# Causal attention's scores as plain fp32 products of 16 rows, with products of ones between TensorE's work

## The chip, the cores and the metric

The kernel runs on one core of a Trainium2 chip. The metric is the time of one execution on the device, in microseconds; 662.87 us is the median of three runs of the kernel before (662.45 to 664.56).

## The reference, cut to what matters

Two decoder layers on x of 4 sequences, 256 tokens and 256 channels: linear attention, a graph attention over the context and a ternary feed-forward network, then causal attention, latent cross-attention and a mixture of experts, each added to x and normalised. The change is in the causal attention (16 heads of 16 channels):

```python
q, k, v = (proj(Wq), proj(Wk), proj(Wv))
...
q = q * cos + rotate_half(q) * sin
k = k * cos + rotate_half(k) * sin
scores = jnp.einsum('bhqd,bhkd->bhqk', q, k) / math.sqrt(HD)
causal = jnp.triu(jnp.ones((S, S), bool), k=1)
scores = jnp.where(causal, -jnp.inf, scores)
attn = jax.nn.softmax(scores, axis=-1)
out = jnp.einsum('bhqk,bhkd->bhqd', attn, v)
out = out.transpose(0, 2, 1, 3).reshape(B, S, H)
return jnp.einsum('bsh,oh->bso', out, Wo)
```

## The kernel before

It is written for the five engines by hand: each has its own program, in which the order of the instructions is fixed, and semaphores hold an instruction until another engine has reached a count. TensorE's helper `claim(b)` waits until whoever read PSUM bank b last is done with it, and notes who will read it next. The stages follow one another, a (linear attention), b (graph attention), c (feed-forward), d (causal attention), e (latent attention), then the experts; the end of a stage is interleaved with the start of the next.

Stage d works on tiles of 128 tokens and on steps of two heads. For each of the 8 tiles T, TensorE projects queries and keys (`queries_keys`, two products of 512 columns) and values (`values`). VectorE applies the rotary embedding (`rotate`: a product with cosines, two with sines, a sum) and writes 512 floats a token to `roped`. ScalarE's `rounded` makes two copies of the result rounded to fp32r, each channel in two of four slots, and VectorE's `rest` writes what the rounding left into the other two, so that 64 rows of a head hold high and low parts and one product of 64 rows in fp32r sums the pairs. That is 2048 floats a token, 16 transposes of 128 by 128 in four rounds (`turn_heads`, banks 6 and 7), and four moves of 512 columns by ScalarE (`move_heads`) to `qkt`.

The 32 steps k = 8 b + i (four sequences b, eight pairs of heads i) are pipelined. In step k TensorE issues `scores(k + 1)`: for two heads u and two row tiles s a product of 64 rows and 256 columns, the heads on rows 0 to 63 and 64 to 127 of the array and in two of the banks 0 to 2. Each bank comes free with VectorE's masked row minimum (`d_max`, line 1651, which reads 128 columns for s = 0 and 256 for s = 1). ScalarE takes the exponentials (line 1193), VectorE the reciprocals (line 1665), GpSimd scales the rows (line 1952, `d_norm`), TensorE transposes them in `turn(k - 2)` (three transposes a head, banks 3 and 4, line 360), VectorE and ScalarE move one head each (lines 1671 and 976), and every second step `mix` multiplies by the values into bank 5 (line 732). Into the steps of a sequence the preparation of the next is laid: projections in i = 0 and 7, values in i = 2, head turning in i = 3 to 6, rotations in VectorE's i = 0 and 1, and `out_pieces` (line 379) of the sequence before.

Step 32 begins stage e: its step 0 issues `scores(0)` (line 816, pairs of 64-row fp32r products), `scores(1)`, and from `LATENTS` the queries (1, 0) by `latent_queries` (line 800, bank 7). That bank comes free when VectorE has written the rest of query 7 (line 1594), which follows ScalarE's rounded copy of it; ScalarE takes this copy after the exponentials of `scores(0)` (line 1215).

Near the end of stage b, the dictionary `FOLDS` lays the products that fold weights of the latent attention (line 646 for those of kind "c") into numbered steps, 64 and 65 being the last; TensorE has the turning of the graph attention (line 360) and `gat_mix` (line 530) around them, then the transposes of the normalised X (line 1360) for the feed-forward network.

At the very start TensorE waits for the constants and for the first weights, and then projects (`project_queries`, line 392).

`A0`, `A1` and `RD` are regions of SBUF over which the stages lay their tiles; the trace calls them A and RD.

Of the kernel before, what the change touches and what calls it, by code (L numbers as in the profile page):

```python
# [30 lines left out]
F32R = mybir.dt.float32r  # L31
# [53 lines left out]
def build_decoder(nc, x, x_t, ctx_rows, ctx_t, wa, gat_w0, gat_w1, gat_a, gat_b, ffn1, ffn3, ffn2,  # L85
# [3 lines left out]
    with ctx:  # L89
# [110 lines left out]
        roped = carve(Q0, 1024, 2, 512)  # L200
        rp = [carve(A0, 4096, 2048), carve(A0, 6144, 2048)] + [carve(A1, 5120 + 2048 * (T % 2), 2048) for T in range(2, TILES)]
        pd, ns_d = carve(A1, 9216, 6, 384), carve(A1, 11520, 3, 384)
        qkt, atd, ptd = carve(RD, 0, 32, S), carve(E1, 0, 4, S), carve(E1, 1024, 8, 384)
# [51 lines left out]
        d_zero, d_hi, d_lo, d_rec, d_norm = sem("d_zero"), sem("d_hi"), sem("d_lo"), sem("d_rec"), sem("d_norm")  # L255
# [93 lines left out]
        def _(pe):  # L349
# [328 lines left out]
            def turn_heads(T, i):  # L678

                if i == 0:  # L680
                    pe.wait_ge(d_hi, T + 1)
                    pe.wait_ge(d_lo, T + 1)
                ps = claim(6 + i % 2, (d_qkt, 4 * T + i + 1))
                at = 8 * (i % 2) + 4 * (i // 2)
                for c in range(4):
                    last = transpose(ps[:, c * P:(c + 1) * P], rp[T][:, (at + c) * P:(at + c + 1) * P])
                last.then_inc(rp_ps, 1)

            def stage_d():

                fold_outputs()
                for T in range(2):
                    for i in range(4):
# [3 lines left out]
                def scores(m):  # L697
# [4 lines left out]
                    if h % 8 == 0:  # L702
                        pe.wait_ge(d_qkt, 4 * (2 * b + 1) + 2 + h // 4)
# [40 lines left out]
                for k in range(DP * B + 5):  # L744
                    b, i = k // DP, k % DP
                    T = 2 * b + 2
                    if k + 1 < DP * B:
                        scores(k + 1)
                    if T < TILES:
# [4 lines left out]
                        if 3 <= i < 7:  # L754
                            turn_heads(T + i // 5, 2 * ((i + 1) % 2))
# [1344 lines left out]
```

## Time and profile before

| what | before |
|---|---|
| median of three runs | 662.87 us |
| the profiled execution's own time | 662.46 us |
| its span, first to last instruction | 660.6 us |
| mean granted TensorE clock | 0.971 |
| TensorE, VectorE, ScalarE, GpSimd busy | 596.9, 477.9, 401.5, 289.5 us |

Times in the trace are counted from the first instruction, and 1.9 us of the execution lie around the span. PE is TensorE's matrix products, PEld its weight loads, DVE VectorE, ACT ScalarE, POOL GpSimd. A product's duration holds the modelled way out of the array, so rows of TensorE overlap by some 0.1 to 0.2 us; what a burst costs is read from its start to the start of the next. A plain fp32 product stands in the trace as two instructions, an fp32r product or a transpose as one.

### The profile page before, as it was taken

Reading aid. Unit: us, or ns where it says so; the run is one execution under the profiler, and the core shown is the slowest. Engines: PE = TensorE matmul, PEld = TensorE weight load, DVE = VectorE, ACT = ScalarE, POOL = GpSimd, SP = SyncE. Lnnn points to the kernel's source line nnn. Section 1 sums busy time; section 2 is a strip of 40 time slices with the busy share of each in tenths; the row PEclk is TensorE's granted clock in tenths of the full one; section 3 lists DMA queues with packets and bytes.
Section 4 is the critical chain, followed back from the end, with each engine's and each line's share of the span. In section 5 each row is a group of like instructions: output and inputs, shape, how many; then the busy total and the mean of one; then the engine's idle time right before and its main releaser. Section 6 shows DMA issues by size and latency. Waiting matters only on the chain.

```text
span 660.6 us, 13403 instructions
## 1 busy us (share of the span) xinstructions
PE 596.9 (90%) x4374; PEld 476.9 (72%) x4374; DVE 477.9 (72%) x1492; ACT 401.5 (61%) x1192; POOL 289.5 (44%) x484
## 2 busy tenths in 40 slices
PE   6998879999889997879888799999999999999994
PEld 2676657878667675555767677887777888888883
DVE  2788998777958768696786787878786775555556
ACT  2387788979943558897985546655555654333221
POOL 1626676757732004463974744443463224221002
PEclk9999789999989998999989899999999999999997
DMA  8700003411040032000000000000001111000001
GB/s 243 256 2 2 1 2 89 159 42 65 1 160 1 0 111 82 0 2 1 1 2 1 3 1 1 2 1 1 3 1 49 49 49 49 0 1 1 1 0 64
DMA packets 7689, 24.82 MB, mean 38 GB/s; under 512 B 2141, under 2 KB 3101, under 8 KB 7005
## 3 DMA queue, kind: packets, MB, share of 16 engines
q1 hardware_dynamic: 7621, 23.97, 11.1%
q8 instruction: 36, 0.59, 0.4%
q14 instruction: 32, 0.26, 0.1%
HBM read 22.92 MB, written 1.05 MB: 36 GB/s over the span
## 4 chain that ended last, share of the span: by engine, by line
PE 61%; DVE 18%; ACT 12%; issue 7%; POOL 1%; DMA 1%; DVEq 0%; POOLq 0%; SPq 0%; ACTq 0%
PE bank L913 13%; PE bank L360 9%; PE bank L926 6%; PE bank L840 4%; PE bank L800 3%; PE bank L816 3%; DVE A L1463 3%; ACT A L1193 3%; PE bank L856 3%; DVE A L1472 2%; PE bank L401 2%; PE bank L667 2%; PE bank L585 2%; ACT A L1059 2%; DVE stat L1333 1%
## 5 line engine op out<-in xcount | busy, mean ns | idle before, releaser
L360 PE MATMUL bank<-ident,A 128*128 128x128 f32 x864 | 125.4, 284 | 20.6 <-POOL A L1929 8.2
L360 PEld LDWEIGHTS bank<-ident,A 128*128 128x128 f32 x864 | 100.4, 146 | 39.8 <-POOL A L1929 15.4
L1929 POOL TENSOR_SCALAR A<-A 128x256 f32<-128x256 f32 x128 | 82.8, 658 | 46.8 <-DVE A L1454 45.6
L1215 ACT ACTIVATE A<-bank,A 128x256 f32<-128x256 f32 x128 | 58.9, 472 | 52.4 <-DVE A L1705 52.3
L1952 POOL TENSOR_SCALAR A<-A 128x256 f32<-128x256 f32 x128 | 59.0, 479 | 70.6 <-DVE A L1699 70.3
L1952 POOL TENSOR_SCALAR A<-A,sum_d 128x128 f32<-128x128 f32 (+1 forms) x128 | 58.7, 476 | 52.6 <-DVE sum_d L1665 52.5
L913 PE MATMUL bank<-RF 128*128 128x512 f32 x288 | 67.7, 390 | 0.0
L1059 ACT ACTIVATE A<-A 128x256 f32<-128x256 f32 x128 | 63.5, 501 | 0.0
L1267 ACT ACTIVATE A<-bank 128x512 f32<-128x512 f32 x32 | 19.0, 598 | 69.8 <-PE bank L913 69.8
L913 PEld LDWEIGHTS bank<-RF 128*128 128x128 f32 x288 | 53.3, 188 | 10.6
L1793 DVE TENSOR_TENSOR A<-A,bank 128x512 f32<-128x512 f32 x32 | 21.9, 688 | 53.0 <-ACT A L1267 28.0
L1193 ACT ACTIVATE A<-A,nmin_d 128x128 f32<-128x128 f32 (+1 forms) x128 | 56.8, 457 | 4.2 <-DVE nmin_d L1651 4.2
L1047 ACT ACTIVATE A<-bank 128x512 f32<-128x512 f32 x64 | 37.8, 592 | 21.8 <-PE bank L509 16.3
L1463 DVE CUSTOM_DVE_ANT_0 A<-A 128x256 f32<-128x256 f32 x128 | 49.1, 420 | 0.4 <-issue 0.3
L1651 DVE CUSTOM_DVE_ANT_0 A<-bank,tri 128x128 f32<-128x128 f32 (+1 forms) x128 | 38.5, 351 | 11.7 <-ACT A L1193 7.8
L1705 DVE TENSOR_REDUCE A<-bank 128x2 f32<-128x512 f32 x64 | 42.7, 673 | 4.4 <-PE bank L816 4.3
L1472 DVE COPY A<-bank 128x512 f32<-128x512 f32 x64 | 43.8, 684 | 2.1 <-PE bank L360 2.0
L1960 POOL TENSOR_TENSOR RF<-MW,RF 128x1536 fp32r<-128x1536 f32 (+1 forms) x8 | 21.4, 2670 | 52.4 <-ACT RF L976 52.4
L1880 POOL TENSOR_SCALAR veps<-mean_var 128x4 f32<-128x4 f32 (+1 forms) x13 | 4.0, 311 | 90.5 <-DVE mean_var L1336 61.8
L1712 DVE COPY A<-bank 128x512 f32<-128x512 f32 x64 | 41.0, 681 | 1.1 <-PE bank L360 1.1
L508 PE MATMUL bank<-R,RA 104*128 104x256 f32 x128 | 40.5, 337 | 0.2 <-ACT A L1047 0.2
L926 PEld LDWEIGHTS bank<-RF,RG 128*128 128x128 f32 x288 | 36.0, 191 | 0.9
(186 smaller groups left out, 1475.2 us busy)
## 6 DMA issues: line engine op xcount, KB each, us to landing
MW<-moe_dram SPq DMA_DIRECT2D x8, 768.0 KB, 4.4
MW<-ffn_dram SPq DMA_DIRECT2D x3, 768.0 KB, 18.2
MW<-m_q_dram SPq DMA_DIRECT2D x2, 1024.0 KB, 7.1
MW<-m_o_dram SPq DMA_DIRECT2D x1, 2048.0 KB, 9.2
MW<-m_kcq_dram SPq DMA_DIRECT2D x2, 768.0 KB, 6.8
XT<-x_t_dram SPq DMA_DIRECT2D x2, 512.0 KB, 5.8
X<-x_dram SPq DMA_DIRECT2D x1, 1024.0 KB, 15.4
WEa<-c_sel_dram SPq DMA_DIRECT2D x1, 832.0 KB
```

Source lines behind the costliest of these rows:

```text
L360: return pe.transpose(dst, src, ident[:])
L913: last = pe.matmul(ps[:], w_[:, part, c, mc * P:(mc + 1) * P], x_[:, c, :], start=(i == 0), stop=(i == 5))
L926: last = pe.matmul(ps[:, (tt % 2) * D:(tt % 2 + 1) * D], g_[:, (2 * u + mc) % 4, tt * P:(tt + 1) * P], w_[:, 2, mc, :], start=(i == 0), st ...
L1059: last = act.activation(pb[:, n % 4, s * S:(s + 1) * S], eb[:, n % 2, s * S:(s + 1) * S], ACT.Exp, bias=nmax_b[:, n % 4, s:s + 1], scale=-1.0,
L1193: last = act.activation(pd[:, n % 6, o:o + w], ns_d[:, n % 3, o:o + w], ACT.Exp, bias=nmin_d[:, n % 6, s:s + 1], scale=-1.0, accum_out=sum ...
L1215: last = act.activation(pe_[:, n % 6, s * S:(s + 1) * S], bank[n % 3][:, s * S:(s + 1) * S], ACT.Exp, bias=nmax_e[:, n % 6, s:s + 1], accu ...
L1463: last = dve.tensor_tensor_reduce(eb[:, n % 2, s * S:(s + 1) * S], nl[:, n % 2, s * S:(s + 1) * S], mask[lp % 2][:, 2 * j + s, :], 1.0, BI ...
L1472: dve.tensor_copy(ptb[n // 4 % 2][:, n % 4, :], bank[2 + n % 2][:]).then_inc(b_ev, 1)
L1705: dve.tensor_reduce(nmax_e[:, n % 6, :], bank[n % 3][:].rearrange("p (s n) -> p s n", s=2), AX.X, ALU.max, negate=True).then_inc(e_max, 1)
L1712: dve.tensor_copy((pte1 if n // 4 % 2 else pte0)[:, n % 4, :], bank[3 + n % 2][:]).then_inc(e_ev, 1)
L1929: last = pool.tensor_scalar(w, w, sum_b[:, n % 4, s:s + 1], 1.0, ALU.mult, ALU.mult)
L1952: last = pool.tensor_scalar(w, w, sums[:, n % ring, s:s + 1], 1.0, ALU.mult, ALU.mult)
```

## The change

- `rotate` writes its sum straight to `roped[T]`, each head's 16 channels in the first half of 32 floats: 1024 floats a token, plain fp32. `rounded` and `rest` and their semaphores go.
- `turn_heads` and `move_heads` take two rounds a tile instead of four, 8 transposes instead of 16.
- `scores` multiplies 16 rows in plain fp32. Its two heads lie on two different groups of 32 rows, and the first row tile takes 128 columns instead of 256.
- `qkt` lies in A0 instead of RD.
- `keep_busy(n, b_)` is new: n products of ones into bank b_, read by nobody. Nine stand before the first projection, three and ten before `scores(1)` and `scores(2)` of stage d, one in every `turn`, five in step 0 of stage e. In `turn` the wait for the bank now comes before the wait for the normalised rows.
- The fold steps 64 and 65 become 62 and 63.
- In step 0 of stage e the queries (1, 0) and the five products of ones are issued before `scores(1)` instead of the queries after it.

```diff
-         55: (1, "b", 3, 5), 60: (1, "c", 0, 7), 61: (1, "c", 1, 7), 64: (1, "c", 2, 0), 65: (1, "c", 3, 0)}
+         55: (1, "b", 3, 5), 60: (1, "c", 0, 7), 61: (1, "c", 1, 7), 62: (1, "c", 2, 0), 63: (1, "c", 3, 0)}
...
+            def keep_busy(n, b_):
+
+                ps = claim(b_)
+                for _ in range(n):
+                    pe.matmul(ps[:, 0:P], ones[:], ones[:], start=True, stop=True)
...
             def turn_heads(T, i):
 
                 if i == 0:
-                    pe.wait_ge(d_hi, T + 1)
-                    pe.wait_ge(d_lo, T + 1)
-                ps = claim(6 + i % 2, (d_qkt, 4 * T + i + 1))
-                at = 8 * (i % 2) + 4 * (i // 2)
+                    pe.wait_ge(d_rope, T + 1)
+                ps = claim(6 + i, (d_qkt, 2 * T + i + 1))
                 for c in range(4):
-                    last = transpose(ps[:, c * P:(c + 1) * P], rp[T][:, (at + c) * P:(at + c + 1) * P])
+                    at = (c // 2) * 512 + (2 * i + c % 2) * P
+                    last = transpose(ps[:, c * P:(c + 1) * P], roped[T][:, at:at + P])
                 last.then_inc(rp_ps, 1)
...
                     ps = [claim((2 * m + u) % 3, (d_max, 2 * m + u + 1)) for u in range(2)]
-                    c = 16 * (b % 2) + h // 2
+                    c = 16 * (b % 2) + 4 * (h // 8) + h // 4 % 2
                     for s in range(2):
                         for u in range(2):
-                            q = 64 * u
-                            last = pe.matmul(ps[u][:, s * S:(s + 1) * S], qkt[q:q + 64, c, s * P:(s + 1) * P],
-                                             qkt[q:q + 64, 8 + c, :], start=True, stop=True)
+                            r = 32 * ((h + u) % 4)
+                            last = pe.matmul(ps[u][:, s * S:s * S + (s + 1) * P], qkt[r:r + AD, c, s * P:(s + 1) * P],
+                                             qkt[r:r + AD, c + 2, 0:(s + 1) * P], start=True, stop=True)
...
                 def turn(m):
+                    keep_busy(1, 3)
                     for n in (2 * m, 2 * m + 1):
+                        ps = claim(3 + n % 2, moved(d_evd, d_eva, n))
                         pe.wait_ge(d_norm, n + 1)
-                        ps = claim(3 + n % 2, moved(d_evd, d_eva, n))
...
                 for k in range(DP * B + 5):
                     b, i = k // DP, k % DP
                     T = 2 * b + 2
+                    if k < 2:
+                        keep_busy(3 + 7 * k, 5)
                     if k + 1 < DP * B:
                         scores(k + 1)
...
                     if k == 0:
                         pe.wait_ge(kvt_done, 2)
                         scores(0)
+                        latent_queries(1, 0, 7)
+                        keep_busy(5, 6)
                     if k + 1 < PAIRS:
                         scores(k + 1)
-                    for o, (b, m) in enumerate(LATENTS.get(k, ())):
+                    for o, (b, m) in enumerate(LATENTS.get(k, ()) if k else ()):
                         latent_queries(b, m, 7, o * S)
...
             pe.wait_ge(consts_ready, 1)
+            keep_busy(9, 7)
             project_queries(0)
...
-                dve.tensor_tensor(roped[:, T % 2, :], t1, t2, ALU.add).then_inc(d_rope, 1)
-
-            def rest(T):
...
+                if T >= 4:
+                    dve.wait_ge(rp_ps, 2 * (T - 1))
+                to = roped[T].rearrange("p (a h i) -> p a h i", a=2, h=AH)[:, :, :, 0:AD]
+                dve.tensor_tensor(to, heads(t1), heads(t2), ALU.add).then_inc(d_rope, 1)
```

## Rows read from the trace of the kernel before

**Rows 1.** Busy time by stretch: stretch, length, busy us (instructions) by engine, clock, DMA.

```profile
249.70:271.90 22.20, 16.56 (x129) 12.92 (x128) 15.95 (x78) 20.04 (x74) 11.70 (x24) 0.92 0.06 24
271.90:327.80 55.90, 47.68 (x393) 34.38 (x392) 45.56 (x198) 48.13 (x177) 33.17 (x66) 0.97 0.01 1
327.80:362.50 34.70, 28.84 (x253) 22.88 (x252) 25.81 (x117) 26.23 (x98) 22.50 (x50) 0.95 0.01 2
371.00:480.00 109.00, 104.81 (x978) 87.53 (x970) 88.01 (x210) 61.44 (x230) 51.14 (x105) 1.00 0.01 2
```

**Rows 2.** Chain of waits in steps 4 to 7: start, us, engine and line.

```profile
266.55 0.96 ACT RD L976 x2
```

**Rows 3.** TensorE's timeline, 297 to 310 us: start, us, line, operands, count.

```profile
299.76 1.75 PE L360 MATMUL bank<-ident,A 128*128 128x128 f32 x14
301.44 0.50 PE L709 MATMUL bank<-RD 64*128 64x256 f32 x4
301.87 1.99 PE L379 MATMUL bank<-WA,E 128*128 128x256 f32 x8
303.70 1.88 PE L667 MATMUL bank<-WA,XT 128*128 128x512 f32 x4
...
306.17 0.86 PE L732 MATMUL bank<-E,A 128*32 128x256 f32 x16
```

**Rows 4.** VectorE's timeline, 306 to 314 us: the first product of two rotations.

```profile
307.43 0.68 DVE L1608 TENSOR_TENSOR A<-bank,rope 128x512 f32<-128x512 f32 x1
...
311.06 0.68 DVE L1608 TENSOR_TENSOR A<-bank,rope 128x512 f32<-128x512 f32 x1
```

**Rows 5.** Busy time by stretch again: two stretches at the lower clock.

```profile
182.60:186.00 3.40, 3.40 (x26) 1.80 (x24) 2.97 (x7) 0.00 (x0) 2.55 (x5) 0.50 0.00 0
366.90:370.30 3.40, 2.88 (x16) 2.58 (x20) 2.16 (x7) 2.10 (x10) 2.39 (x5) 0.50 0.00 0
```

**Rows 6.** Groups of instructions, 250 to 362 us: count, busy us, mean ns, idle.

```profile
L976 ACT ACTIVATE RD<-bank 128x512 fp32r<-128x512 f32 x24 | 13.1, 604 | 0.2 <-PE bank L360 0.2
...
L1626 DVE TENSOR_TENSOR A<-Q,A 128x512 f32<-128x512 f32 x12 | 7.8, 686 | 0.9 <-ACT A L976 0.9
L976 ACT ACTIVATE A<-Q 128x512 fp32r<-128x512 f32 x12 | 6.8, 616 | 0.0
```

**Rows 7.** TensorE's timeline at the entry of stage e, with idle before and releaser.

```profile
362.55 0.39 PE L816 MATMUL bank<-RF,RD 64*128 64x256 f32 x2
362.77 0.28 PE L816 MATMUL bank<-KVT,R 64*128 64x256 f32 x2
362.89 0.28 PE L816 MATMUL bank<-RF,R 64*128 64x256 f32 x2
...
365.44 0.39 PE L816 MATMUL bank<-RF,RD 64*128 64x256 f32 x2 [1.92 <-ACT A L1215]
...
367.42 0.55 PE L800 MATMUL bank<-RF,WCr 128*128 128x256 f32 x1 [1.00 <-DVE RD L1594]
...
371.05 0.39 PE L816 MATMUL bank<-RF,RD 64*128 64x256 f32 x2
```

**Rows 8.** TensorE's timeline at the start of the kernel.

```profile
5.49 5.18 PE L392 MATMUL bank<-XT,WA 128*128 128x512 f32 x8 [5.49 <-DMA WA<-wa_dram]
...
17.37 3.60 PE L392 MATMUL bank<-XT,WA 128*128 128x512 f32 x8
```

**Rows 9.** TensorE's timeline around the last folds of stage b.

```profile
180.11 0.63 PE L360 MATMUL bank<-ident,A 128*128 128x128 f32 x4 [1.34 <-DVE A L1472]
181.56 0.66 PE L360 MATMUL bank<-ident,A 128*128 128x128 f32 x4 [0.82 <-POOL A L1929]
182.05 1.29 PE L646 MATMUL bank<-A,MW 128*128 128x64 f32 x8
...
185.99 1.10 PE L646 MATMUL bank<-A,MW 128*128 128x64 f32 x8
```

**Rows 10.** VectorE's timeline there: the normalised X.

```profile
181.89 2.03 DVE L1360 TENSOR_SCALAR X<-R,mean_var,rstd 128x256 f32<-128x256 f32 x4
```

More of the change, by code:

```diff
@@ L199, in build_decoder @@
         vp, t1, t2 = carve(A1, 0, 6, 512), carve(A1, 3072, 512), carve(A1, 3584, 512)
-        roped = carve(Q0, 1024, 2, 512)
-        rp = [carve(A0, 4096, 2048), carve(A0, 6144, 2048)] + [carve(A1, 5120 + 2048 * (T % 2), 2048) for T in range(2, TILES)]
+        roped = [carve(A0, 4096 + 1024 * T, 1024) if T < 2 else carve(A1, 5120 + 1024 * (T % 2), 1024) for T in range(TILES)]
         pd, ns_d = carve(A1, 9216, 6, 384), carve(A1, 11520, 3, 384)
-        qkt, atd, ptd = carve(RD, 0, 32, S), carve(E1, 0, 4, S), carve(E1, 1024, 8, 384)
+        qkt, atd, ptd = carve(A0, 0, 24, S), carve(E1, 0, 4, S), carve(E1, 1024, 8, 384)
         nmin_d, sum_d = sb("nmin_d", [P, 6, 2]), sb("sum_d", [P, 6, 2])
@@ L692, in stage_d @@
                 for T in range(2):
-                    for i in range(4):
+                    for i in range(2):
                         turn_heads(T, i)
@@ L1130, in values @@
                 last.then_inc(d_v, 1)
-            def rounded(T):
-                act.wait_ge(d_rope, T + 1)
-                if T >= 2:
-                    act.wait_ge(rp_ps, 4 * (T - 1))
-                slots = rp[T].bitcast(F32R).rearrange("p (a h d i) -> p a h d i", a=2, h=AH, d=4)
-                v = roped[:, T % 2, :].rearrange("p (a h i) -> p a h i", a=2, h=AH)
-                for a, to in enumerate((slots[:, 0, :, 0:2, :], slots[:, 1, :, 0::2, :])):
-                    last = copy(to, v[:, a, :, :].unsqueeze(2).broadcast_to([P, AH, 2, AD]))
-                last.then_inc(d_hi, 1)
             def move_heads(T, i):
-                act.wait_ge(rp_ps, 4 * T + i + 1)
-                at = 16 * (T // 2 % 2) + 8 * (i % 2) + 4 * (i // 2)
+                act.wait_ge(rp_ps, 2 * T + i + 1)
+                at = 16 * (T // 2 % 2) + 4 * i
                 copy(qkt[:, at:at + 4, (T % 2) * P:(T % 2 + 1) * P],
-                     bank[6 + i % 2][:].rearrange("p (c n) -> p c n", c=4)).then_inc(d_qkt, 1)
+                     bank[6 + i][:].rearrange("p (c n) -> p c n", c=4)).then_inc(d_qkt, 1)
             def stage_d():
@@ L1153, in stage_d @@
                 values(1, 2)
-                rounded(0)
-                rounded(1)
                 fold_outputs(range(4))
                 for T in range(2):
-                    for i in range(4):
+                    for i in range(2):
                         move_heads(T, i)
@@ L1175, in stage_d @@
                         if i >= 4:
[L1176 to L1177 removed]
+                            move_heads(T + i // 6, i % 2)
                     if k in (2, 3):
@@ L1614, in rotate @@
                 dve.wait_ge(d_t1, T + 1)
-                if T >= 2:
-                    dve.wait_ge(d_hi, T - 1)
-                    dve.wait_ge(d_lo, T - 1)
-                dve.tensor_tensor(roped[:, T % 2, :], t1, t2, ALU.add).then_inc(d_rope, 1)
-            def rest(T):
-                dve.wait_ge(d_hi, T + 1)
-                v = roped[:, T % 2, :].rearrange("p (a h i) -> p a h i", a=2, h=AH)
-                slots = rp[T].rearrange("p (a h d i) -> p a h d i", a=2, h=AH, d=4)
-                for a, hi, lo in ((0, slice(0, 2), slice(2, 4)), (1, slice(0, 4, 2), slice(1, 4, 2))):
-                    last = dve.tensor_tensor(slots[:, a, :, lo, :], v[:, a, :, :].unsqueeze(2).broadcast_to([P, AH, 2, AD]),
-                                             slots[:, a, :, hi, :], ALU.subtract)
-                last.then_inc(d_lo, 1)
+                if T >= 4:
+                    dve.wait_ge(rp_ps, 2 * (T - 1))
+                to = roped[T].rearrange("p (a h i) -> p a h i", a=2, h=AH)[:, :, :, 0:AD]
+                dve.tensor_tensor(to, heads(t1), heads(t2), ALU.add).then_inc(d_rope, 1)
             def stage_d():
@@ L1634, in stage_d @@
                     rotate(T, T)
-                for T in range(2):
-                    rest(T)
                 norm_stats(2, 1)
@@ L1683, in stage_d @@
                             rotate(T + 1, 6)
-                        if i in (2, 3):
-                            rest(T + i - 2)
                     if k == DP + 4:
@@ L1966, in _ @@
             pool.wait_ge(fo_cs, 4)
-            pool.wait_ge(d_hi, TILES)
-            pool.wait_ge(d_lo, TILES)
+            pool.wait_ge(d_rope, TILES)
             for q in range(4):
```

12 lines of the change are left out of this document (3 added, 9 removed).

## The prediction

> **What bounds the kernel now.** I read first the stretches of the causal-attention stage in the view of busy time by stretch [rows 1]. The reader is to see that no engine alone fills it: in the first eight steps ScalarE is busy 20.0 of 22.2 us, in the next sixteen ScalarE has 48.1 and TensorE 47.7 of 55.9, and only from 371 us on, in the latent attention behind it, TensorE works 104.8 of 109. So a microsecond of TensorE work added before 362 us may be hidden, and one that is lost at 362 to 371 us is not got back. Second, the chain of waits [rows 2]: in steps 4 to 7 two moves of turned heads by ScalarE stand in the chain in every step. Third, TensorE's timeline [rows 3]: from 299.76 to 305.6 each row reaches into the next, so the step with the projections is TensorE's own. Fourth, VectorE's timeline [rows 4]: two rotations, 307.43 and 311.06, 3.63 us apart, with the row minima between them, set the two steps behind it. Fifth, the granted clock [rows 5]: TensorE stands at 0.50, the lower of its two levels (1.2 of 2.4 GHz), from 182.6 to 186.0 and from 366.9 to 370.3; it had been waiting before both. The mean clocks of 0.92, 0.97 and 0.95 in the three stretches between [rows 1] are one such fall each (0.03 x 2 x 55.9 is 3.4 us at half).
>
> **The change, part by part.**
>
> *Rope tiles.* Per tile of 128 tokens two roundings by ScalarE (616 ns each), two subtractions by VectorE (686 ns), two of four moves (604 ns) and 8 of 16 transposes go [rows 6]. Fourteen transposes take 301.44 - 299.76 = 1.68 us, 0.12 each [rows 3], so a tile gives back 1.23 + 1.21 = 2.4 us of ScalarE, 1.37 of VectorE and 0.96 of TensorE. The final addition now writes 16 of every 32 floats; I keep its old duration, the same 512 elements.
>
> *Scores.* Before, four products of 64 rows and 256 columns take 301.87 - 301.44 = 0.43 us [rows 3]. Such products start in pairs on two row groups: 362.77 and 362.89, two every 0.12 us [rows 7]. Four are then 0.24, and about 0.2 us is lost at the ends of the burst. A plain fp32 product stands in the trace as two instructions (two products of 512 columns are the row x4), and eight of 512 columns take 3.60 us with the last one's tail [rows 3, 8], so about 0.43 each: 0.11 for 128 columns, 0.215 for 256. No fp32 product on a row group is in the trace. Nearest are those on column groups: 16 instructions, eight of 256 and eight of 128 columns, in 0.86 us [rows 3]. One after another they would take 8 x 0.215 + 8 x 0.11 = 2.6; four ran at once, both halves of each product in step. I take the same for the two row groups: 2 x 0.11 + 2 x 0.215 + 0.2 = 0.85 us, 0.42 more than before. The bounds: 0.64 (no loss at the ends) and, if the row groups run one after another, 1.30 + 0.2 = 1.5 us.
>
> The Trainium skill says otherwise on order (TensorE: Matmul & The Clock Gate, Part 3, what overlaps and what doesn't): products start and end strictly in program order. By that rule, with each head's two halves issued together, only the second half of one head would meet the first half of the other. The column-group row speaks against it, since in that order its 16 could not end within 1.5 us.
>
> *One product of ones per step.* Two instructions of 128 columns, 0.22 us. It waits for the bank's last move, which the turning waited for already, and comes before the wait for the normalised rows. Where that second wait is later it costs nothing; where TensorE sets the pace it costs 0.22. Bounds 0 and 7 us over 32 steps. Three and ten products at steps 0 and 1 (0.65 and 2.2 us) fall into waits for row minima behind VectorE's rotation, and delay nothing while that rotation (about 2 us) lasts [rows 4].
>
> *Start: nine products on ones (claim of bank 7).* They run while the first weights land at 5.4 us. The first eight 512-column instructions take 5.18 us, the same eight later 3.60 [rows 8]: that is the half level against the full one. If the clock is up by 5.5, 1.6 us are gained; if not, none. The second eight come after no idle either, so TensorE sets this stage and I take 1.5 (0 to 1.6).
>
> *Fold steps 64, 65 to 62, 63.* TensorE waits 1.34 us before 180.11 and 0.82 before 181.56; the two folds at 182.05 and 185.99 take 1.08 and 0.94 us of the path (1.29 and 1.10 with tails), at the half clock [rows 9]. Moved, they lie in those waits, some 0.85 us each at the full clock, and what came after moves up. The next thing late is the normalised X, which VectorE writes from 181.89 to 183.92 [rows 10]; its transposes, which came at 187.4, can't be before 184.0, so at most 3.4. With the fall of the clock gone I take 2.8, with it 1.3.
>
> *Entry and first eight steps.* The head turning of tiles 0 and 1 loses two rounds each, 0.48 us of transposes and a move of 0.6 of which about 0.15 are waited for: some 1.3 per tile on TensorE, and the first row minimum comes about 2.3 us earlier. In the eight steps ScalarE, the pace, drops from 20.0 by two tiles' 4.9 to 15.1. TensorE's 16.6 [rows 1] become 16.6 + 8 x 0.42 + 8 x 0.22 - 16 x 0.12, less 1 to 1.5 for the clock: about 18.4, plus 2 to 2.5 of waits at the two rotations, 20.6 against 22.2. Together -2.3 - 1.6 = -3.9 (-2.5 to -5).
>
> *Sixteen steps in the middle (55.9 us).* Per eight steps TensorE gets 3.4 + 1.8 - 1.9 = +3.3 us, ScalarE -4.9, VectorE -2.7. The step with projections, TensorE's own, grows by 0.65; the two behind rotations by 0.2 together; the step with value projections, so far VectorE's with its subtractions, becomes TensorE's, 3.0 to 3.6; the last four break even. +1.4 per eight, less about 0.9 for the one fall of the clock: +1.9 (-2 to +6.6, if all added work shows).
>
> *Last eight steps (34.7 us).* No rope work is left to save; TensorE gets 8 x 0.64 = 5.1, of which its idle 34.7 - 28.8 = 5.9 [rows 1] hides two thirds, and the clock gives back a part: +1.2 (-1.5 to +3.6).
>
> *Entry of the latent attention.* Queries (1, 0) and five products of ones now stand before scores(1). scores(1) waited until 365.44 for a bank, 2.9 us after scores(0); the queries waited until 367.42 for VectorE's rest of query 7 [rows 7], and this wait doesn't change: ScalarE takes those queries after the exponentials of scores(0) in both kernels. So scores(1), queued behind, starts at 367.4 + 0.75 + 1.1 = 369.2, 3.8 us later. scores(2) needs scores(1)'s first exponential, again 2.9 later: 372.1 against 371.05. With the half clock in that wait, now 4 us long, the queries take 1.4 and the ones 2.1: 373.9. I take +2.0 (+0.7 to +3.5). The latent attention is TensorE's own from there, so this stays.
>
> Sum: -1.5 - 2.8 - 3.9 + 1.9 + 1.2 + 2.0 = -3.1. Against the profiled execution's own 662.46 that is 659.4; the median of the three runs is 0.4 above that execution, so I round up to 659.5.
>
> **The rivals.**
>
> *The row groups don't overlap* (the other side). Place: the score burst of every step; price 1.5 - 0.85 = 0.65 us. It decides from 0.2 us a step on, in the 25 or so steps that TensorE then sets (an estimate: all but those behind a rotation): -3.1 + 25 x 0.65 = +13, 675.5. Against it stand the pairs [rows 7]; for it, that no fp32 product on rows was seen. 0.08.
>
> *They overlap by half*, one head's second part with the other's first: 3 x 0.11 + 2.5 x 0.215 + 0.2, 1.07 us a burst, 0.21 more, 25 x 0.21 = +5.2: 664.7. This is the order by the skill's rule above. The column groups speak against it. 0.13.
>
> *The products of ones don't fill*: they come after the same wait for a bank and are too short, so the clock falls in the middle and in the last eight steps as before. Then 0.9 and some 1.6 us, the most that 3.4 us at half can cost, come back: 662.0. For it: those waits are VectorE's, before the scores, where no ones stand. 0.19.
>
> *TensorE has more room than I count*: the ones lie in waits (-4), and the latent entry costs 0.7: 655. For it: 8.2 us of idle in the middle steps [rows 1]. 0.17.
>
> **How the numbers follow.** My forecast gets 0.43. This kernel's runs lie 662.45 to 664.56, so 0.3%, 2 us, is about what can be told. Faster by more: 0.17 and most of 0.43 (0.38), 0.55. Same: the third rival and the forecast's rest, 0.23. Slower: 0.08 + 0.13 and a remainder of 0.01, 0.22. The range runs from 653.5 (sum with the good ends of middle and entry) to 667 (half overlap and the bad end of the latent entry); it leaves out the first rival and the far good end. The forecast's own range is 656 to 663.
>
> **What would show it.** Right: score bursts of about 0.85 us with two heads' instructions starting together; ScalarE's busy time down by some 19 us and VectorE's by 11; first eight instructions in 3.6 us; value-projection steps of 3.6 us with TensorE full; scores(1) of the latent attention 6 us or more behind scores(0). Wrong: bursts near 1.1 or 1.5 us; falls of the clock where they were; or scores(1) still 3 us behind.

## The result, and the profile after

Ten runs of the changed kernel have a median of 659.19 us (657.98 to 662.60), ten of the kernel before 663.17 (662.35 to 665.35): a ratio of 0.9938, with an interval of 0.9925 to 0.9952. It is 4 us faster, as forecast (659.5). From the ratios below, runs more than 1.5% above the fastest of their kernel are left out: two of e2's twelve, and none of any other kernel.

The page of the changed kernel, its span and busy times:

```profile
span 659.3 us, 13678 instructions
PE 612.7 (93%) x4556; PEld 488.1 (74%) x4556; DVE 469.4 (71%) x1476; ACT 386.7 (59%) x1160; POOL 284.2 (43%) x484
```

TensorE is busy for 15.8 us more than before, ScalarE for 14.8 less, VectorE for 8.5 less. This profiled execution took 661.11 us at a mean clock of 0.979. The five fastest of the ten runs, 657.98 to 658.95 us, all stood at 0.985. So the two profiled executions differ by only 1.35 us, not by the 4 of the medians, and falls of the clock have to be counted before anything else is compared.

Busy time by stretch (columns as in [rows 1]): stage d in the three parts of [rows 1], then the two stretches at the lower clock level that the trace has between 100 us and the last 10 us:

```profile
243.90:264.90 21.00, 20.76 (x179) 16.14 (x178) 15.52 (x81) 17.68 (x70) 9.82 (x24) 1.00 0.20 80
264.90:320.30 55.40, 52.54 (x457) 37.03 (x456) 41.94 (x194) 41.58 (x163) 29.55 (x68) 1.00 0.01 2
320.30:355.70 35.40, 32.75 (x305) 25.62 (x304) 24.98 (x112) 24.63 (x93) 22.33 (x49) 1.00 0.01 2
361.70:365.10 3.40, 3.40 (x22) 2.95 (x21) 0.09 (x1) 0.00 (x0) 0.34 (x1) 0.51 0.00 0
460.70:464.10 3.40, 3.40 (x18) 2.88 (x19) 2.16 (x5) 2.21 (x9) 2.99 (x6) 0.51 0.01 2
```

The reader is to see three things. The clock stands at 1.00 through stage d, where each part before had one fall of 3.4 us. TensorE, in the middle part busy 47.7 of 55.9 us before, is now busy 52.5 of 55.4: some 5 us more busy time went into 8 us of idle, and the part became 0.5 shorter. Since 3.3 us of the busy time before were spent at half the clock, the work itself grew by some 6.5 us (an estimate), as forecast (2 x 3.3). And there is one fall late in stage e, at 460.7, that the trace before does not have.

The timeline of TensorE at the start, at the folds, in one score burst and at the entry of stage e, which answer to [rows 8], [rows 9], [rows 3] and [rows 7]:

```profile
1.50 4.21 PE L362 MATMUL bank<-ones 128*128 128x128 f32 x18 [1.50 <-POOL ones L1865]
5.79 4.15 PE L397 MATMUL bank<-XT,WA 128*128 128x512 f32 x8
...
177.86 1.00 PE L651 MATMUL bank<-A,MW 128*128 128x64 f32 x8
179.36 0.63 PE L365 MATMUL bank<-ident,A 128*128 128x128 f32 x4 [0.50 <-DVE A L1463]
179.82 1.00 PE L651 MATMUL bank<-A,MW 128*128 128x64 f32 x8
...
184.45 1.04 PE L365 MATMUL bank<-ident,X 128*128 128x128 f32 x8
...
187.11 1.17 PE L590 MATMUL bank<-R,ternary 128*128 128x512 f32 x4 [1.19 <-issue]
...
290.44 0.92 PE L713 MATMUL bank<-A 16*128 16x128 f32 x8
291.30 0.66 PE L365 MATMUL bank<-ident,A 128*128 128x128 f32 x4
...
355.73 0.39 PE L822 MATMUL bank<-RF,RD 64*128 64x256 f32 x2
...
360.61 0.35 PE L806 MATMUL bank<-RF,WCr 128*128 128x256 f32 x1 [3.90 <-DVE RD L1585]
...
361.39 2.01 PE L362 MATMUL bank<-ones 128*128 128x128 f32 x10
363.33 0.58 PE L822 MATMUL bank<-RF,RD 64*128 64x256 f32 x2
...
366.90 0.39 PE L822 MATMUL bank<-RF,RD 64*128 64x256 f32 x2
```

The ones fill the first wait, and the first eight products take 4.15 us where they took 5.18 and, later, 3.60 [rows 8]. The two moved folds, 177.86 and 179.82, lie ahead of and between the turnings at the full clock, 1.00 us each with their tails, and the stretch at half [rows 5] is gone. A score burst takes 291.30 - 290.44 = 0.86 us, the price forecast. And scores(1), 363.33, stands 7.6 us behind scores(0), the queries ahead of it having waited 3.90.

First starts of the same work in the two traces, in us; the last column is what each stretch lost or gained:

| first start of | before | after | the stretch up to it |
|---|---|---|---|
| products with weights | 5.49 | 5.79 | +0.30 |
| edge sums of the graph attention (L508, now L513) | 38.61 | 37.88 | -1.03 |
| gate-and-up products (L585, now L590) | 190.03 | 187.11 | -2.19 |
| scores(0) of stage d | 249.72 | 243.98 | -2.83 |
| scores(8) | 271.9 | 264.9 | -1.23 |
| scores(24) | 327.8 | 320.3 | -0.5 |
| scores(0) of stage e | 362.55 | 355.73 | +0.7 |
| scores(3) of stage e | 373.95 | 370.80 | +3.7 |
| first product of the experts | 513.85 | 512.57 | +1.9 |

From there on both are equal (130.7 us to the last of the experts' products on the inputs). The column adds up to -1.3 us, the difference of the two traces. The traced execution of the changed kernel was the eighth of its ten by time; no trace shows where the faster ones, at 0.985, save the rest.

### The profile page after: what moved, and what is told of

It is laid out like the page before. It is cut to its first block, busy times and chain, and to the rows that moved or that the text cites. A ratio compares the mean times of both kernels' runs of the same rounds, so it can differ in the third digit from the quotient of the medians.

```text
span 659.3 us, 13678 instructions
## 1 busy us (share of the span) xinstructions
PE 612.7 (93%) x4556; PEld 488.1 (74%) x4556; DVE 469.4 (71%) x1476; ACT 386.7 (59%) x1160; POOL 284.2 (43%) x484
## 4 chain that ended last, share of the span: by engine, by line
PE 69%; DVE 16%; ACT 7%; issue 6%; POOL 1%; DVEq 0%; POOLq 0%; ACTq 0%
PE bank L921 13%; PE bank L365 11%; PE bank L934 6%; PE bank L846 4%; PE bank L806 4%; PE bank L713 3%; PE bank L822 3%; PE bank L862 3%; DVE A L1454 3%; PE bank L362 2%; PE bank L406 2%; ACT A L1068 2%; ACT A L1206 2%; DVE A L1463 2%; PE bank L590 2%
## 5 line engine op out<-in xcount | busy, mean ns | idle before, releaser
L365 PE MATMUL bank<-ident,A 128*128 128x128 f32 x800 | 117.2, 280 | 14.4 <-POOL A L1906 8.3
L365 PEld LDWEIGHTS bank<-ident,A 128*128 128x128 f32 x800 | 91.5, 144 | 32.2 <-POOL A L1906 15.6
L1929 POOL TENSOR_SCALAR A<-A,sum_d 128x128 f32<-128x128 f32 (+1 forms) x128 | 52.8, 434 | 54.4 <-DVE sum_d L1644 54.1
L985 ACT ACTIVATE A<-bank 128x512 f32<-128x512 f32 (+3 forms) x58 | 25.9, 475 | 27.1 <-PE bank L406 17.3
L513 PE MATMUL bank<-R,RA 104*128 104x256 f32 x128 | 39.6, 331 | 0.2 <-ACT A L1056 0.2
## 6 DMA issues: line engine op xcount, KB each, us to landing
X<-x_dram SPq DMA_DIRECT2D x1, 1024.0 KB, 13.6
```

The costliest lines, as they stand in the source:

```text
L365: return pe.transpose(dst, src, ident[:])
L513: pe.matmul(to, sel_r[:, h, :], rows[:, j * S:(j + 1) * S], start=True, stop=False)
L1929: last = pool.tensor_scalar(w, w, sums[:, n % ring, s:s + 1], 1.0, ALU.mult, ALU.mult)
```

## The experiments

Each was run beside the kernel before on the same chip, and the ratios are to that one. For comparison, the changed kernel has 0.9938.

| run | what it is | median us, runs | ratio, interval |
|---|---|---|---|
| e3_one_row_group | both heads on one row group | 688.33, 6 | 1.0354 (1.0322 to 1.0387) |
| e4_scores_alone | only the rope tiles and scores | 663.66, 12 | 1.0006 (0.9986 to 1.0027) |
| e2_no_ones_in_turn | no ones in the steps | 662.96, 10 | 0.9972 (0.9940 to 1.0004) |
| e5_folds_alone | before, with the folds moved | 660.76, 12 | 0.9949 (0.9930 to 0.9968) |
| e8_no_start_ones | no ones at the start | 664.07, 12 | 0.9991 (0.9961 to 1.0022) |
| e1_old_entry | old order at stage e's entry | 655.76, 6 | 0.9888 (0.9853 to 0.9923) |
| e6_old_entry_ones | e1, eight ones at the entry | 660.05, 12 | 0.9939 (0.9914 to 0.9964) |
| e7_queries_first | e1, ScalarE's query copies first | 655.57, 6 | 0.9876 (0.9832 to 0.9919) |
| e11_first_no_start | e7, no ones at the start | 657.99, 8 | 0.9909 (0.9875 to 0.9944) |
| e12_changed_order_first | changed order without its five ones, copies first | 656.18, 10 | 0.9903 (0.9871 to 0.9936) |
| e9_ones_in_waits | e7, ones in two long waits | 664.83, 12 | 1.0002 (0.9975 to 1.0030) |
| e10_only_in_waits | e9, no ones in the steps | 661.88, 12 | 0.9965 (0.9938 to 0.9991) |

**Do the two row groups work at once?** In e3 the second head's scores are the first head's, so that both stand on one group of rows; the work is the same.

```diff
-                            r = 32 * ((h + u) % 4)
+                            r = 32 * (h % 4)
```

> The changed kernel with both heads of a step read from one group of 32 rows, so that the second head's scores are the first head's again; the same products otherwise. Theory A (the change is affordable because two row groups run at once): the burst goes from 0.85 us to about 1.5, and with some 25 steps set by TensorE the kernel takes 14 us more than the changed one, ratio to before near 1.015 (1.008 to 1.022). Rival (the burst is short for another cause, such as halves that overlap in any rows): burst still 0.85 to 1.0, time within 2 us of the changed kernel.

One burst's products in the view by line, of the changed kernel and then of e3: duration of one (least, median, most), first and last start.

```profile
L713 PE MATMUL bank<-A x8: 270/373/377, 290.4 to 291.0; 16*128 16x128 f32 x4, 16*128 16x256 f32 x4
```

```profile
L713 PE MATMUL bank<-A x8: 270/373/377, 304.9 to 306.1; 16*128 16x128 f32 x4, 16*128 16x256 f32 x4
```

The instructions are the same, but the last starts 0.6 us after the first on two groups and 1.2 on one; the bursts are 0.86 and 1.51 us (306.38 - 304.87). So the groups work at once, whole and not by half. The Trainium skill (TensorE: Matmul & The Clock Gate, Part 3, what overlaps and what doesn't) has products start and end strictly in program order; taken as the second rival took it, the burst would be 1.07, and the trace disagrees. The Trainium skill's table of advice (TensorE: Matmul & The Clock Gate, Why this matters for your kernels) says that products on distinct row groups run concurrently, and with that the trace agrees. The whole cost against the kernel before, 25 us, is more than the 13 of the first rival: part of it is the clock, which in e3's stage d stood at half for 34 us.

**What are the scores worth alone?** e4 has the rope tiles, the head turning and the fp32 scores; the folds, the entry of stage e and all ones are as before.

```diff
-                    keep_busy(1, 3)
...
-                    if k < 2:
-                        keep_busy(3 + 7 * k, 5)
...
-            keep_busy(9, 7)
```

> The changed kernel with the rope tiles, head turning and fp32 scores alone: no products of ones anywhere, folds in steps 64 and 65, old order at the entry of the latent attention. Theory A (the saved work at the entry of stage d and in its first eight steps is real, the rest of stage d about even): 2 to 4 us less than before, ratio 0.994 to 0.997. Rival (the saving is made by the fillers and the folds; longer bursts eat what the rope gives back): within 1 us of before or slower, ratio 0.999 to 1.004.

Nothing is gained, though the entry of stage d is shorter here too: 56.90 us from the gate-and-up products to scores(0), where before it was 59.69 and in the changed kernel 56.87. Busy time by stretch in e4, two waits and what followed each:

```profile
247.40:250.90 3.50, 1.61 (x16) 0.83 (x14) 3.40 (x14) 1.96 (x9) 0.00 (x0) 1.00 1.02 420
251.00:261.20 10.20, 9.20 (x35) 6.77 (x36) 4.08 (x28) 5.31 (x22) 4.89 (x12) 0.50 0.01 5
291.80:295.20 3.40, 1.85 (x17) 1.55 (x18) 3.40 (x19) 2.08 (x10) 1.26 (x4) 1.00 0.00 0
295.30:305.50 10.20, 10.20 (x51) 6.98 (x50) 2.55 (x14) 5.35 (x20) 3.52 (x9) 0.50 0.01 2
```

TensorE was busy for half of a stretch, and then the clock stood at half for 10.2 us, three times as long as in any fall of stage d before.

**What are the ones in the steps worth?** e2 is the changed kernel without them.

```diff
                 def turn(m):
-                    keep_busy(1, 3)
```

> The changed kernel without the one product of ones in each step's turning; the wait for the bank stands behind that for the rows again. Theory A (the ones lie in waits and keep the clock up): the clock falls once or twice between 244 and 356 us, and the time is 0 to 2 us more than the changed kernel's, ratio to before 0.994 to 0.997. Rival (TensorE sets the pace of stage d, so each product costs its 0.22 us): 3 to 5 us less, ratio 0.986 to 0.990.

Busy time by stretch in e2:

```profile
281.30:284.70 3.40, 1.21 (x12) 1.00 (x12) 3.37 (x13) 2.08 (x8) 0.88 (x2) 1.00 0.00 0
284.80:298.40 13.60, 13.60 (x68) 9.52 (x67) 4.38 (x24) 7.17 (x28) 4.87 (x12) 0.50 0.01 1
```

The same pattern, with a fall of 13.6 us. The mean clocks of its ten runs are 0.965 to 0.981, those of the changed kernel's ten 0.977 to 0.985. Its best runs, at 0.981, take 656.4 and 656.8 us, where the changed kernel at 0.981 takes 659.4 and 660.6. So the ones do cost work, some 3 us. That they buy more than that in clock is likely here, but hardly more than the noise: by the ratios the changed kernel is 2.3 us ahead of e2, with an interval of as much to either side.

How much a fall costs can be read from stretches that are otherwise alike. The middle sixteen steps take 55.39 us in the changed kernel with no fall, 56.96 in e8 with one of 3.4 us, and 58.52 in e7 with one of 6.8. The last eight take 35.43 with none and 38.44 in e1 with 6.8 (38.55 in e8, with as much). The rows with falls, of e8, e7 and e1:

```profile
265.41:322.37 56.96, 54.10 (x457) 37.95 (x457) 42.05 (x194) 41.58 (x163) 29.43 (x68) 0.97 0.01 2
263.46:321.98 58.52, 55.67 (x458) 39.04 (x457) 42.06 (x194) 41.58 (x163) 29.42 (x68) 0.94 0.01 2
320.61:359.05 38.44, 35.79 (x306) 27.77 (x306) 25.11 (x112) 24.83 (x93) 22.26 (x48) 0.91 0.01 2
```

That is 0.45 us for each us at half. It is measured where TensorE is busy for 93 to 95% of the time; for the kernel before, whole executions give about the same: beside e5 its three runs at a mean clock of 0.965 take 667.6 us, its two at 0.977 661.0, 6.6 us for some 16 at half. With 0.45, stage d from its scores(0) to that of stage e can be put at the full clock (an estimate, from these rows):

| kernel | stage d, us | of it at half | without the falls |
|---|---|---|---|
| before | 112.8 | 10.2 | 108.2 |
| e4, scores alone | 117.3 | 20.4 | 108.1 |
| e2, no ones in the steps | 115.1 | 13.6 | 109.0 |
| the changed kernel | 111.8 | 0 | 111.8 |

By the estimate, the rope work taken from ScalarE and VectorE and the score work given to TensorE come out even, and the ones in the steps cost 2.8 us. The eight steps from scores(16) to scores(24) say it without an estimate, since before, the changed kernel and e10 (no ones in the steps, but two products, 0.44 us, ahead of scores(18)) have no fall there:

```profile
301.44:327.83 26.39, 23.96 (x203) 17.25 (x202) 20.68 (x91) 22.47 (x84) 17.45 (x34) 1.00 0.01 1
292.76:320.30 27.54, 27.10 (x233) 19.26 (x232) 19.69 (x93) 20.37 (x80) 16.20 (x36) 1.00 0.01 2
298.81:325.47 26.66, 25.91 (x222) 17.78 (x221) 19.76 (x93) 19.50 (x79) 15.31 (x33) 1.00 0.01 2
```

Without ones in the steps (e10) the eight steps take 0.3 us more than before, with them 1.15.

What the ones buy differs from trace to trace. With the same ones in every step, the changed kernel, e6 and e12 have no fall in stage d, but e1 and e7 have 6.8 us at half and e8 and e11 10.2; without them e2 and e10 have 13.6 and e4 20.4. (e9, which has them too, has 20.4; e9 and e10 have further ones that come too late, as told below.) And e10, without them, is 2.5 us ahead of e9, which has them (an interval of 2.5 to either side). So on balance their worth isn't settled.

**Folds and start.** e5 changes only the step numbers in `FOLDS`, 64 and 65 to 62 and 63, in the kernel before. e8 is the changed kernel, e11 is e7, each without the line `keep_busy(9, 7)` at the start.

> The kernel before with the last two folds at steps 62 and 63 in place of 64 and 65, and nothing else of the change. Theory A (the folds go into TensorE's waits, and what came after moves up for good): in the traces of before and after, the stretch from the edge sums to the gate-and-up products lost 2.2 us; here the start of those products moves up by 2.2 to 2.9 us, and the time falls by 1.5 to 3 us, ratio 0.996. Theory B (the gain of that stretch is taken back later, by a fall of the clock that comes elsewhere or by the waits at the head of the causal attention): products up by 2 us, the time within 0.8 us, ratio 0.999 to 1.001.

> The changed kernel without the nine products of ones at the very start. Theory A (they gain what the two traces show at the edge sums, 0.7 us, because the clock still rose only at 6.8 us): 659.9 where the changed kernel gives 659.2, ratio 0.994 to 0.996, the first eight instructions 5.2 us. Theory B (as forecast, 1.5 us): 660.7, ratio 0.996 to 0.997. Theory C (they gain nothing that lasts): ratio 0.993 to 0.994.

> The kernel of e7 without the nine products of ones at the start. In e8 their absence cost 3.5 us where the edge sums, counted from the first product with weights, came only 1.3 us later. Theory A (the rest in e8 were falls of the clock that come and go between executions): 1.0 to 1.7 us over e7, 656.6 to 657.3, ratio 0.989 to 0.990, and a like gap at equal granted clock. Theory B (the ones at the start shift all that comes after against the clock's falls, so that without them falls come in the causal attention and at the latent entry): 658.5 to 660, ratio 0.992 to 0.995.

In e5 the stretch from the edge sums to the gate-and-up products is 148.10 us where before it was 151.42, and the ratio makes 3.4 us of it (2.1 to 4.6): the gain lasts. Not all of it need be the folds'. Between 50 and 101 us, where its instructions are those of before, e5's trace has 10.2 us at half and those of before and of the changed kernel 13.7 each. With the folds moved and 13.7 us at half ahead of them the stretch takes 149.2 to 149.3 us (the changed kernel, e1, e6, e12), so at like falls the folds give some 2.2 us, and the rest goes with the earlier fall that e5 lacks. Eleven of e5's twelve runs stand at 0.977, most of those before at 0.971 to 0.974; why is open. Busy time by stretch in e5, where [rows 5] had the clock at half:

```profile
180.40:183.80 3.40, 3.15 (x34) 2.12 (x32) 3.40 (x11) 2.21 (x7) 3.40 (x7) 1.00 0.39 120
```

For the start, one pair of traces is too little: the first weights land anywhere from 5.5 to 6.1 us. From the first product with weights to the first edge sum, the nine traces of kernels with the nine ones have 31.6 to 32.5 us (mean 32.0), the five without have 33.1 to 34.7 (mean 33.6). So the ones at the start are worth about 1.5 us. Two first bursts, of e11 and of e7:

```profile
5.57 6.75 PE L397 MATMUL bank<-XT,WA 128*128 128x512 f32 x8 [5.57 <-DMA WA<-wa_dram]
5.94 3.67 PE L397 MATMUL bank<-XT,WA 128*128 128x512 f32 x8 [0.74 <-DMA WA<-wa_dram]
```

The eight take 6.75 us in e11, without the ones, 5.18 before, 4.15 in the changed kernel and 3.67 in e7, with the same nine ones. The clock column reads 1.00 at this place in every trace, so that the clock came up during these products, earlier with the ones, is read from their durations alone.

By the ratios e8 lost 3.5 us against the changed kernel and e11 2.2 against e7, with intervals of some 2 and 4 us to either side; e8 came out above all three of its theories, e11 between its two. e8's trace has falls of 3.4 us at 289.3 and of 6.8 at 330.3 and 364.4, where the changed kernel's, from stage d to the entry of stage e, has one of 3.4 at 361.7 alone. Whether those follow from the missing ones or come and go is open.

**The entry of stage e.** e1 puts back the old order and leaves out the five ones. e6 has it with eight ones alone between scores(0) and scores(1). In e7 ScalarE takes its two copies of queries 6 and 7 before the exponentials of scores(0). e12 does that in the changed order, without the five ones.

```diff
                     if k == 0:
                         scores(0)
-                        latent_queries(1, 0, 7)
-                        keep_busy(5, 6)
...
-                    for o, (b, m) in enumerate(LATENTS.get(k, ()) if k else ()):
+                    for o, (b, m) in enumerate(LATENTS.get(k, ())):
```

e7 adds this to ScalarE's program (and keeps the copies from being taken again at their old place):

```diff
                 for k in range(DP * B + 3):
+                    for m in QUERY_STEPS.get(k - 1 - 3 * DP, ()) if k > DP * B else ():
+                        latent_queries(0, m, 6 + m % 2)
                     if k >= DP * B:
                         latent_step(k - DP * B - 1)
```

> The changed kernel, but in step 0 of the latent attention scores(1) stands before the queries (1, 0) again and the five products of ones are gone. Theory A (the new order costs 2.7 us, as the two traces say: scores(2) comes 4.15 us earlier than before where scores(0) came 6.8 earlier): 2.5 us less than the changed kernel, ratio to the kernel before near 0.990, scores(1) 3 us behind scores(0) instead of 7.6. Rival (the wait is only moved: without the ones the clock falls there and gives the gain back): within 0.7 us of the changed kernel, ratio 0.993 to 0.995.

> The changed kernel with the old order at the head of the latent attention, and eight products of ones alone between its scores(0) and scores(1), in a bank that nothing else wants there. Theory A (the ones lie in TensorE's wait and hold the clock up; what the change lost there was the wait for the queries that stands ahead of scores(1)): scores(1) some 2.9 us behind scores(0), no fall of the clock at 361 to 366, so the 1.6 us of such a fall come back: 653 to 656 us, ratio 0.985 to 0.990, as fast as the changed kernel with the old entry or 1 us faster. Theory B (ones delay scores(1) by their own length, or the fall comes anyway a little later): 657 to 660, ratio 0.992 to 0.995, as the changed kernel.

> The changed kernel with the old order at the head of the latent attention and no ones there; ScalarE takes its copies of the latent queries before the exponentials of scores(0), not after them. Theory A (what holds the queries back is the engine order behind those exponentials, and queries that come early fill TensorE's wait with work that has to be done): the queries' products stand before 363 us, scores(2) no later than in the old entry, 652 to 656, ratio 0.983 to 0.989. Theory B (ScalarE's copies wait for the rest of the rope products by VectorE, and the exponentials behind them are then late, so scores(1) and scores(2) are): scores(2) 1 to 3 us later than in the old entry, 657 to 660, ratio 0.991 to 0.995.

> The changed kernel's order at the latent entry (the latent queries ahead of scores(1), without the five products of ones), with ScalarE's copies of those queries first as in e7. Theory A (the order itself costs nothing, it was the wait of 3.9 us that stood ahead of scores(1)): the queries lie in the wait for the first exponentials, scores(2) 6 to 6.6 us behind scores(0), where the changed kernel has 11.2 and e7 6.4; the time that of e7, 654.5 to 656, ratio 0.986 to 0.988. Theory B (queries ahead of scores(1) still hold it back, by VectorE's rest of the rope products or by their own 0.8 us): scores(2) 7.5 us or more behind scores(0), 656.5 to 658.5, ratio 0.989 to 0.992.

What held the queries in the changed kernel stands in ScalarE's timeline and then VectorE's:

```profile
357.47 0.47 ACT L1206 ACTIVATE A<-bank,A 128x256 f32<-128x256 f32 x1 [4.08 <-DVE A L1682]
...
359.28 0.67 ACT L985 ACTIVATE R<-bank 128x256 fp32r<-128x256 f32 x2
```

```profile
359.71 0.75 DVE L1585 TENSOR_TENSOR RD<-bank,R 128x256 fp32r<-128x256 f32 x2 [1.68 <-ACT R L985]
```

ScalarE idles 4.08 us ahead of the exponentials, which it takes before the copies; the copies come at 359.28, VectorE's rest behind them, and the queries' bank is free at 360.5. In e7 ScalarE takes the copies inside that idle time (its timeline), and TensorE's timeline follows:

```profile
355.93 0.38 ACT L983 ACTIVATE R<-bank 128x256 fp32r<-128x256 f32 x1 [0.87 <-PE bank L806]
356.63 0.38 ACT L983 ACTIVATE R<-bank 128x256 fp32r<-128x256 f32 x1 [0.32 <-PE bank L806]
359.14 0.47 ACT L1206 ACTIVATE A<-bank,A 128x256 f32<-128x256 f32 x1 [2.12 <-DVE A L1682]
```

```profile
357.40 0.39 PE L822 MATMUL bank<-RF,RD 64*128 64x256 f32 x2
...
360.31 0.39 PE L822 MATMUL bank<-RF,RD 64*128 64x256 f32 x2 [1.92 <-ACT A L1206]
...
361.21 0.39 PE L806 MATMUL bank<-RF,WCr 128*128 128x256 f32 x1
...
363.79 0.39 PE L822 MATMUL bank<-RF,RD 64*128 64x256 f32 x2
...
367.07 0.39 PE L822 MATMUL bank<-RF,RD 64*128 64x256 f32 x2 [0.43 <-ACT A L1206]
```

From scores(0) to scores(3) e7 takes 9.67 us with the clock up; e4, with the old order and the clock up, 10.95; before, 11.40 with 3.4 us at half; e1, 12.71 with 6.8 at half; the changed kernel, 15.06 with 3.4. So the change lost some 4 us at this place, the old order saves most of them (by the ratios e1 is 3.3 us ahead of the changed kernel, with an interval of 2.5 to either side), and the earlier copies save 1.3 more where the clock is up (10.95 - 9.67). Of the changed kernel's 7.60 us from scores(0) to scores(1), 1.94 are the ones, most of it at half (361.39 to 363.33). e12 came out as its second theory: scores(2) stood 9.66 us behind scores(0), the queries having waited 2.13 ahead of scores(1), and its ratio is 0.9903. It took 12.56 us to scores(3), with 6.8 at half; what of that is the order's and what the clock's isn't shown.

e6 fell to its rival, and shows why. TensorE's timeline there:

```profile
360.12 3.78 PE L362 MATMUL bank<-ones 128*128 128x128 f32 x16 [3.48 <-DVE RD L1584]
363.83 0.58 PE L822 MATMUL bank<-RF,RD 64*128 64x256 f32 x2
```

I had taken bank 6 for free; it holds query 6 until VectorE's rest of it. The ones waited 3.48 us for it, with the engine idle and scores(1) queued behind them, and then ran at half.

**Ones in the long waits of stage d.** e9 puts them ahead of the scores of steps 14 and 26, e10 has them there (and two ahead of steps 10 and 18) and none in the steps.

```diff
                     if k < 2:
                         keep_busy(3 + 7 * k, 5)
+                    if k in (13, 25):
+                        keep_busy(8, 3)
```

> The kernel of e7 (old entry order, ScalarE's copies of the latent queries first) with eight more products of ones ahead of the scores of steps 14 and 26, where its trace shows TensorE waiting 1.96 and 1.5 us for row minima, in a bank whose mover has been done by then. Theory A (the falls of the clock in the causal attention, 6.8 us at half in e7, follow those two waits, and ones in them hold it up): no fall from 242 to 348, the stage 2 to 3 us shorter, 652 to 653.5, ratio 0.983 to 0.985, runs closer together. Theory B (the falls come where the clock is looked at, whatever stands in two waits of 2 us): falls as in e7, 655 to 656.5, ratio 0.987 to 0.990.

> The kernel of e9 without the one product of ones in every step: ones only ahead of the scores of steps 10, 14, 18 and 26 (two, eight, two and eight), where TensorE waits for row minima. Theory A (the ones of every step are work where TensorE sets the pace, some 3 us in 32 steps by e2's runs at equal clock, and the clock needs only the long waits filled): 649.5 to 651.5, ratio 0.979 to 0.982. Theory B (the small idle times in the other steps add up, and the clock falls without the ones in each step, as it did in e2): at least one fall of 6.8 us or more in the causal attention, 655 to 660, ratio 0.987 to 0.994, runs 6 us apart or more.

The same mistake again. TensorE's timeline in e9, then VectorE's:

```profile
288.01 3.78 PE L362 MATMUL bank<-ones 128*128 128x128 f32 x16 [2.97 <-DVE E L1652]
291.72 1.65 PE L713 MATMUL bank<-A 16*128 16x128 f32 x8
```

```profile
287.34 0.08 DVE L1632 DVE_READ_ACCUMULATOR2_ANT nmin_d<- 128x1 f32 x1
287.34 0.17 DVE L1646 RECIPROCAL sum_d<-sum_d 128x4 f32<-128x4 f32 x1
287.43 0.53 DVE L1652 COPY E<-bank 128x384 f32<-128x384 f32 x1
```

Bank 3 is moved by VectorE behind the very row minima that TensorE waits for, so the ones start when the wait is over, and delay scores(14) by some 4.3 us, 0.6 for that move and 3.7 of their own. In e10 the same ones start at 287.90, after 3.19 us of idle. Both runs came out above both of their theories, and neither tells whether ones in those waits would hold the clock: the question as put wasn't tried. They do not show that the wait alone brings a fall, either. The changed kernel has the same wait, and the clock stays up behind it (its timeline, then two stretches):

```profile
287.34 0.92 PE L713 MATMUL bank<-A 16*128 16x128 f32 x8 [1.97 <-DVE nmin_d L1630]
```

```profile
283.20:286.60 3.40, 2.17 (x20) 1.60 (x18) 3.37 (x10) 2.60 (x10) 1.23 (x3) 1.00 0.00 0
286.60:290.00 3.40, 2.66 (x28) 2.11 (x32) 3.40 (x21) 2.58 (x10) 1.98 (x6) 1.00 0.00 0
```

## Why the prediction was right, point by point

| term | forecast | measured | from |
|---|---|---|---|
| start | -1.5 | -1.5 (-1.03 in the pair) | nine traces against five |
| folds | -2.8 | -2.2 in the pair, -3.3 and -3.4 in e5, with one fall fewer ahead of them | first starts; its trace, its ratio |
| entry of stage d | -2.3 | -2.8 | first starts |
| first eight steps | -1.6 | -1.2 | first starts |
| middle sixteen | +1.9 | -0.5 | first starts |
| last eight | +1.2 | +0.7 | first starts |
| entry of stage e | +2.0 | +2.7 to scores(2), +3.7 to scores(3) | first starts |

The mechanisms were the forecast's: the burst (0.86 us, forecast 0.85), the full clock at the folds, ScalarE's load falling away in the first eight steps, and scores(1) queued behind the queries' wait. Two terms were mis-sized, in opposite directions. That the sum still lies 0.3 us from the median is in part luck: the two traces differ by 1.3 us where the sum had 3.1, and the median reaches 4.0 by executions with less time at half than the traced one.

*The middle sixteen steps* are 2.4 us better than the sum. A fall of the clock costs 1.6 us by the stretches above, not 0.9: each us at half loses 0.45. Without its own fall the kernel before would take some 54.4 us (an estimate), so the added work shows with +1.0, where I had summed +2.8: more of it lay in the idle time than I took step by step. Not everywhere: from scores(16) to scores(24), with no fall in either trace, it shows with 27.54 - 26.39 = 1.15, near the 1.4 forecast for eight steps: the step with projections grew from 5.51 to 6.16 us, by the 0.65 forecast, and the one with value projections from 3.01 to 3.65 (forecast 3.6). The eight steps ahead of them, with the fall before, went from 29.55 to 27.85. This is the part of the fourth rival (more room) that was right.

*The entry of stage e* is worse by 0.7 to 1.7 us: I followed it only to scores(2), and the delay reaches to scores(3), 15.06 - 11.40 = 3.7. My bound of +3.5 was just too low. The first starts show another +1.9 behind it, which I had not forecast: 1.6 of it go with the fall at 460.7, since stretches from scores(3) to the experts without one take 140.2 us (e1, e6, e7, e8) and with one 141.7 to 141.9 (the changed kernel, e2, e4).

*The third rival* (the ones don't fill) did not come true in the changed kernel's trace, whose stage d has no fall, but it isn't refuted: e1, e7, e8 and e11 have the same ones in their steps and 6.8 to 10.2 us at half. By the estimates above the falls before cost stage d 4.6 us, and those of the scores without ones 6 to 9. *Busy times*: I forecast 19 us less for ScalarE and 11 for VectorE, and 14.8 and 8.5 went. I had multiplied durations; moves of turned heads start every 0.48 us [rows 2], and 32 x 0.48 = 15.4. *The start.* The first eight products were to take 3.60 us and took 4.15; in e7 they took 3.67. The forecast read 5.18 us [rows 8] as the price at half, but e11 shows 6.75 for the same eight, so they were part at either level before too. Over nine traces against five the term still came to 1.5 us; in the pair it was 1.0. *The folds.* The forecast put both folds at the half clock; the second, at 185.99, came as the fall [rows 5] ended.

Of the three parts that gain, the folds (2.2 to 3.4) and the start (1.5) have nothing to do with the scores. The best of the kernels run, e7, is 1.24% faster than the one before (0.81 to 1.68), e1 1.12% (0.77 to 1.47), both by leaving out the changed order and its ones at one place, e7 with ScalarE's copies moved as well.

## What to carry to other kernels

Before you put filler on an engine, ask for whom its buffer waits: ones in a bank whose reader stands behind the work you are waiting for fill nothing, and hold up the queue behind them by the wait and by their own length. When work moves from side engines to TensorE, compare stretches at the same granted clock first; a change that comes out even at the full clock can win or lose 1% by the falls that it brings or avoids. And follow a moved wait until the two traces run in step again, not only to the first instruction behind it.

## What the runs showed of the hardware that was not expected

Falls of the clock were 3.4 us long in stage d before and 10.2, 10.2 and 13.6 us in e4 and e2, though TensorE was busy throughout two of the three (10.20 of 10.20 and 13.60 of 13.60 us). Where they come shifts between kernels whose instructions up to there are the same: at 287.8 us in e7, not at all in stage d of the changed kernel. And each us at half costs 0.45 us of time where TensorE sets the pace, in four stretches of three kernels (e7, e8, e1).
